# Placing the transposes of a block between the product tiles of the next block

## What was changed

The steps get other lags and other places in the turn. TensorE's products of a block are split in three steps (tiles 0 and 1; tile 2; tile 3), with the transposes of the block before after the first, and its transposes back after the second. VectorE's scan stands between the second and third tile's adds. The longest lag falls from 4 to 3 on all engines.

```diff
-                    pipeline(pool, EB, 2, 2, [(4, finish), (0, split), (2, fetch), (4, put)])
+                    pipeline(pool, EB, 2, 2, [(3, finish), (0, split), (1, fetch), (3, put)])
...
-                    pipeline(act, EB, 2, 2, [(0, split), (1, init_early), (4, square_early), (1, init_mid), (4, square_late),
-                                             (1, init_late), (3, evacuate)])
+                    pipeline(act, EB, 2, 2, [(0, split), (1, init_early), (3, square_early), (1, init_mid), (3, square_late),
+                                             (1, init_late), (2, evacuate)])
...
-                    def accumulate(b, s, q):
-                        for t in range(TB):
+                    def accumulate(b, s, q, tiles):
+                        for t in tiles:
...
-                    pipeline(dve, EB, 2, 2, [(4, means), (1, accumulate), (2, scan), (1, get_indices), (3, put_indices)])
+
+                    def accumulate_first(b, s, q):
+                        accumulate(b, s, q, (0, 1))
+
+                    def accumulate_last(b, s, q):
+                        accumulate(b, s, q, (2, 3))
+                    pipeline(dve, EB, 2, 2, [(3, means), (1, accumulate_first), (2, scan), (1, accumulate_last),
+                                             (0, get_indices), (2, put_indices)])
...
-                    def products(b, s, q):
+                    def products(b, s, q, tiles):
                         pe.wait_ge(b_hi, b + 1)
                         pe.wait_ge(b_lo, b + 1)
-                        for t in range(TB):
+                        for t in tiles:
...
-                    pipeline(pe, EB, 2, 2, [(1, products), (2, transpose), (3, back)])
+
+                    def products_first(b, s, q):
+                        products(b, s, q, (0, 1))
+
+                    def products_third(b, s, q):
+                        products(b, s, q, (2,))
+
+                    def products_last(b, s, q):
+                        products(b, s, q, (3,))
+                    pipeline(pe, EB, 2, 2, [(1, products_first), (2, transpose), (1, products_third), (2, back),
+                                            (1, products_last)])
```

## The program it belongs to

```python
h = jnp.einsum('nf,hfd->hnd', x, W)              # 8 heads, 256 x 256 each
...
alpha = ex / den[dst]
out = jax.ops.segment_sum(h_h[src] * alpha[:, None], dst, num_segments=N)
return (acc + g_h * out, None)                   # summed over the heads
...
agg = agg + gw @ bias_gat
res = agg + x[:, :D]
```

## Baseline

| What | Value |
|---|---|
| median of 3 runs | 3302.74 us |
| the profiled execution, its span | 3302.45 us, 3300.7 us |
| TensorE busy over the span | 2891.1 us (88%) |
| VectorE, ScalarE, GpSimd busy | 2565.6, 1798.2, 2027.7 us |
| products L1247, L1248, L1249: mean of one | 392, 390, 390 ns |
| idle of TensorE before them | 12.1, 0.0, 0.0 us over 1568 each |
| weighted adds on VectorE L1183: mean of one, idle before | 478 ns, 284.0 us, of which 267.3 us end with a product |
| granted TensorE clock, 1000 to 1800 us | 1.00 in each 200 us |

### Profiler output for the unedited kernel

The page is one execution under the profiler, slowest core; times in us unless marked ns, Lnnn a source line. Parts: engine busy times, 40 slices in busy tenths (PEclk is TensorE's granted clock), DMA queues, the critical chain, the costliest instruction groups (busy, mean ns, idle before and its releaser), DMA issues. The chain is left out here.

```text
span 3300.7 us, 69930 instructions
## 1 busy us (share of the span) xinstructions
PE 2891.1 (88%) x16568; PEld 2412.4 (73%) x16568; DVE 2565.6 (78%) x6251; ACT 1798.2 (54%) x4294; POOL 2027.7 (61%) x2092
## 2 busy tenths in 40 slices
PE   6999999944999999999999966888865557999998
PEld 5888888833888888888888856777764555777776
DVE  6888888876777777777777756999984556888887
ACT  3887887851233333333333325777764555777777
POOL 6677677612455555555555555666657776777775
PEclk7999999976999999999999988999996668999999
DMA  7888888830112121212121217999977886777776
GB/s 225 282 285 288 286 283 286 283 110 29 50 61 67 60 67 61 66 60 66 61 65 62 67 43 258 340 341 338 343 280 199 228 224 183 233 232 232 234 231 207
DMA packets 265359, 603.35 MB, mean 183 GB/s; under 512 B 41735, under 2 KB 137625, under 8 KB 265172
## 3 DMA queue, kind: packets, MB, share of 16 engines
q1 hardware_dynamic: 199006, 463.56, 40.8%
q0 software_dynamic: 65856, 139.12, 15.6%
q10 hardware_dynamic: 438, 0.00, 0.0%
HBM read 408.85 MB, written 236.48 MB: 196 GB/s over the span
## 5 line engine op out<-in xcount | busy, mean ns | idle before, releaser
L1183 DVE SCALAR_TENSOR_TENSOR acc<-bank,beta_cols_sb,acc 128x256 f32<-128x256 f32 x1176 | 506.1, 478 | 284.0 <-PE bank L1249 267.3
L1247 PE MATMUL bank<-w_hi,hi 128*128 128x512 f32 x1568 | 615.2, 392 | 12.1 <-POOL lo L1082 12.1
L1249 PE MATMUL bank<-w_hi,lo 128*128 128x512 f32 x1568 | 611.3, 390 | 0.0
L1248 PE MATMUL bank<-w_lo,hi 128*128 128x512 f32 x1568 | 611.0, 390 | 0.0
L1710 POOL DMA_INDIRECT gin_e<-gcn_tab,lidx_e x392 | 410.9, 1048 | 121.2 <-issue 104.9
L1132 ACT ACTIVATE acc<-bank,beta_cols_sb 128x256 f32<-128x256 f32 x392 | 164.8, 474 | 567.1 <-PE bank L1249 556.0
L1738 PE MATMUL bank<-wc,rt_e 128*128 128x256 f32 x1568 | 392.4, 393 | 0.0
L1247 PEld LDWEIGHTS bank<-w_hi,hi 128*128 128x128 f32 x1568 | 295.0, 188 | 72.1 <-issue 12.3
L1249 PEld LDWEIGHTS bank<-w_hi,lo 128*128 128x128 f32 x1568 | 294.8, 188 | 61.7
L1248 PEld LDWEIGHTS bank<-w_lo,hi 128*128 128x128 f32 x1568 | 295.1, 188 | 59.8
L1738 PEld LDWEIGHTS bank<-wc,rt_e 128*128 128x128 f32 x1568 | 282.8, 190 | 75.4 <-issue 44.6
(11 more groups left out here) (261 smaller groups left out, 7612.9 us busy)
## 6 DMA issues: line engine op xcount, KB each, us to landing
node_tab<-nrow SPq DMA_DIRECT2D x98, 520.0 KB, 4.0
rin<-node_tab SPq DMA_DIRECT2D x98, 520.0 KB, 6.7
x_tab<-xo SPq DMA_DIRECT2D x98, 520.0 KB, 5.6
xn<-in_x SPq DMA_DIRECT2D x98, 512.0 KB, 5.2
xin<-in_x SPq DMA_DIRECT2D x98, 512.0 KB, 7.3
x1in<-x_tab SPq DMA_DIRECT2D x98, 512.0 KB
out_x<-xo_e SPq DMA_DIRECT2D x98, 512.0 KB, 2.7
gcn_tab<-trow SPq DMA_DIRECT2D x49, 520.0 KB
```

What stands on the lines that cost most here:

```text
L1183: nc.vector.scalar_tensor_tensor(acc[:, t % 2, h, :], bank[n][:, h * D:(h + 1) * D], beta_cols_sb[:, 2 * n + h, bass.ds(u, 1)], acc[:, t % ...
L1247: nc.tensor.matmul(bank[n][:, :], hi[:, s, a, e], w_hi[:, a, w], start=a == 0, stop=False)
L1248: nc.tensor.matmul(bank[n][:, :], hi[:, s, a, e], w_lo[:, a, w], start=False, stop=False)
L1249: last = nc.tensor.matmul(bank[n][:, :], lo[:, s, a, e], w_hi[:, a, w], start=False, stop=a == A - 1)
```

## On the chip

New time over old: 0.9967, so close to no change.

The kernel after takes 3290.93 us, the median of 7 runs (3287.64 to 3293.79), beside 3302.24 us for the kernel before in 7 runs (3299.27 to 3303.91). The ratio is 0.9967, with a 95% interval of 0.9958 to 0.9977: about 11 us (8 to 14 us) faster.

A forecast was written before the change was run, and what follows sets the result against it. The prediction took TensorE to set the pace where the change acts. Dearer switches, transposes ahead of the products' end and a shorter drain summed to 8.2 + 2.4 - 16.1 = -5.5 us, about 3298 us, range 3290 to 3306 us.

The forecast's parts named there:

- TensorE sets the pace of the stage, without idle time: Product stage: TensorE's instructions follow without idle time, 23.54 us from one group of transposes to the next; other engines wait.
- The drain gives back 16.1 us: After the last products: two blocks left to finish instead of three, 23.9 us instead of 40.0 us.
- 2.4 us of transposes move ahead of the products' end: End of the product stage: one group of transposes and two groups back now precede the products' end, adding 2.4 us.
- The transposes back do not make TensorE wait for the scan: Product stage: the third tile's products last over 5 us, covering the scan's start after about 2 us and its 2.44 us.
- Each block pays 0.17 us for one more switch between products and transposes, 8.2 us in all: Product stage on TensorE: one more entry and return cost 0.08 + 0.09 us in each of 48 blocks, +8.2 us.
- The likeliest case named: Whole kernel: time within 0.2% of the kernel before, given a chance of 0.52.
- The rival named: TensorE's switches cost 0.45 us, adding 13 us, for 3311 us; slower by over 0.2% was given 0.13.

## Review

### Why the prediction was right, and which step of it missed

The main cause of the measured outcome is the drain, the time from the end of the stage's last product to the start of the next stage. With one turn less in the pipeline (the longest lag falls from 4 to 3, on TensorE from 3 to 2), two blocks instead of three are finished in it, and it fell from 48.2 to 32.1 us, 16.1 us less. Of these, 13.7 us are the turn and 2.4 us the scan, which no longer stands ahead of the first row sums. With the transposes in their new places but every step at its old lag, three blocks were left, the drain took 45.8 us, the products 3.2 us longer, and the kernel 3303.8 us, ratio 1.0003 (0.9994 to 1.0013): no gain. With the new lags and the transposes in other places (after the first and after the fourth tile) it took 3289.26 us, ratio 0.9959 (0.9945 to 0.9973): all of it. With the kernel before made one turn longer, the drain took 61.9 us and the kernel 3315.77 us, ratio 1.0039 (1.0024 to 1.0053).

Point by point:

- *TensorE sets the pace of the stage, without idle time.* This held. Before and after, it is busy in every microsecond between 850 and 1950 us, and a turn of one block takes 23.54 us before (866.69 to 1949.53 us, 46 turns) and 23.57 us after (831.78 to 1939.73 us, 47 turns). So nothing could be gained per block; what was to be had lay at the ends of the stage.
- *The drain gives back 16.1 us.* This held, term by term: 16.1 us measured. The first finishing add was put at 5.5 - 2.4 = 3.1 us after the products and came at 3.1 us (1955.50 after 1952.42 us); each of the two blocks was put at 10.4 us and took 10.4 us.
- *2.4 us of transposes move ahead of the products' end.* This held: from the first product to the end of the last, 1155.16 instead of 1151.11 us went by, 4.05 us more, of which three groups of transposes account for 2.4 us at 0.8 us a group.
- *The transposes back do not make TensorE wait for the scan.* This held. In the trace of the change a scan runs from 1917.62 to 1920.07 us and the transposes back start at 1922.50 us, 2.4 us later.
- *Each block pays 0.17 us for one more switch between products and transposes, 8.2 us in all.* This is the step that failed: it was sized five times too large. The products took 4.05 us longer and 2.4 us of that are transposes, which leaves 1.6 us, or 0.03 us a block. The prediction took the 0.87 us of the first group, against 0.79 us of the second, as the price of entering from products, and the 0.48 us of the first product behind the groups, against 0.39 us, as the price of returning, and added the two. But 0.87 us is the plain time of eight transposes that start 0.109 us apart. The group ahead of products only looks shorter, because the first product starts 0.03 us after the last transpose; that product is then 0.31 instead of 0.23 us ahead of the next, so what one interval saves the next one loses. On the average of the stage, entering takes 0.232 us where a product follows a product in 0.227 us, and returning 0.343 us where 0.336 us would be 0.109 + 0.227: about 0.01 us a block for a switch. In the trace the rest of the 0.03 us lies between the products themselves, which start 227.1 instead of 226.9 ns apart; what makes them do so stays open. With the wait between the groups taken out, the groups still stood 0.87 us apart and the turn stayed at 23.55 us, so no price was hidden in the wait either.

With 1.6 us in place of 8.2 us the sum is 1.6 + 2.4 - 16.1 = -12.1 us, which is what the stage lost, 1199.4 to 1187.3 us. The measured ratio, 0.9967 (0.9958 to 0.9977), is 8 to 14 us. So the direction and the cause were right, and 3290.93 us lies inside the range of 3290 to 3306 us. It does so by 0.93 us, and single runs went from 3287.64 to 3293.79 us: that it lies just inside and not just outside is luck. The likeliest case named, a change within 0.2%, did not come about. The sum has a small slip besides: 3302.74 - 5.5 is 3297.2 us and not 3298 us.

The rival named, a switch of 0.45 us a block and 3311 us in all, was wrong by a factor of more than ten in that price: all that the products took longer beyond the transposes is 0.03 us a block.

The Trainium skill, page "Perfetto Trace Analysis", section "DMA Instruction — SWDGE (GPSIMD)", says that the recorded end of a transfer which GpSimd issues, as the scatters here are, is the end of descriptor generation and not the landing of the data. The trace agrees: after the change the last scatter's record ends at 1976.26 us, while the DMA engines are still 13% busy from 1976.3 to 1977.0 us and idle from 1978 us on. The drain was therefore counted to the start of the next stage and not to the last record.

### What to carry to other kernels

When an engine is busy without a gap through a stage, moving work inside the stage gains little (here nothing, with the new places alone), and the software pipeline's length is what remains: every turn of lag is paid once, at the end, as a whole pass of the finishing engines (13.7 us here for a turn less as for a turn more, as the fetches of a block move along; 10.4 us is a pass without fetches). Such a turn can be saved by giving the dependent step (here the scan) a stretch of the bottleneck's work to run under inside the same turn. That TensorE would else have waited in every turn is argued, not shown; behind the last product, with nothing between the two groups, it waited 2.77 us. Count the blocks behind the last product in the trace and price them by the distance of their finishing steps. The price of a switch is the sum of all intervals between starts from well ahead of the border to well behind it: one interval at a border can be short and the next one long by the same amount, and either of them alone, or both added as costs, gives a price that is not there.

### What the runs showed of the hardware

- Two groups of eight transposes that follow one another take 0.87 + 0.79 us from start to start, and 0.80 and 0.79 us when products stand around each; the first product after a group lasts 0.48 us instead of 0.39 us in all these traces. Both differences have one source: transposes start 0.109 us apart, the first product starts 0.03 us after the last transpose, and the second product 0.31 us after the first, where others are 0.23 us apart. In sum, going from products to a group of transposes and back costs about 0.01 us.
- From the last scatter's record to the next stage 8.3 us pass in both kernels, and in nearly all of them no engine has an instruction that counts as busy, and the DMA is idle. This is the table of stretches of the kernel after (span of the stretch, busy time of each engine and its instructions, granted clock, DMA share, GB/s):

```profile
1970.00:1976.30 6.30, 0.00 (x0) 0.00 (x0) 0.00 (x0) 0.59 (x4) 3.95 (x4) 0.50 0.14 51
1976.30:1977.00 0.70, 0.00 (x0) 0.00 (x0) 0.00 (x0) 0.00 (x0) 0.00 (x0) 0.50 0.13 42
1977.00:1978.00 1.00, 0.00 (x0) 0.00 (x0) 0.00 (x0) 0.00 (x0) 0.00 (x0) 0.50 0.01 0
1978.00:1979.00 1.00, 0.00 (x0) 0.00 (x0) 0.00 (x0) 0.00 (x0) 0.00 (x0) 0.50 0.00 0
1979.00:1984.50 5.50, 0.00 (x0) 0.00 (x0) 0.00 (x0) 0.00 (x0) 0.00 (x0) 0.50 0.00 0
```

The data have landed by 1978 us, so some 6.5 us go to the end of the stage itself. The trace holds one instruction there that the busy times leave out: an instruction named DRAIN on GpSimd (not the drain told of above), which follows its wait for the last scatters and lasts 6.60 us, from 1977.71 us here and from 1990.92 us in the kernel before. The other engines wait for GpSimd's end of the stage. What this instruction waits for is not shown. The change leaves it as it is.
